# Loading quantization scales from one stored row per group instead of four copies, in a layernorm + S4 + int4 SwiGLU kernel

## The chip, the core and the metric

The kernel runs on one core of one Trainium2 chip. The metric is the device time of one execution in microseconds; for the kernel before the median of 3 runs is 1449.33 us (1448.25 to 1449.80). Engines are named as in the profile: PE is TensorE (PEld its weight loads), DVE VectorE, ACT ScalarE, POOL GpSimd, SP the engine that issues most transfers; SPq and ACTq are the instruction queues of SP and ACT. "DMA" stands for the core's 16 DMA engines together. The diff touches only how SP's loads of scales are shaped.

## The reference

The input x has 2048 rows of 1024 numbers. With xn the layernorm of a row, the result is x plus two terms: a convolution along the row with a kernel K of an S4 state space model (plus D times the row), and a SwiGLU feed-forward block whose three weight matrices are stored in 4 bits with a scale and a zero for each group of 64 inputs.

```
x = L0_attn_u
xn = _layernorm(x, axis=-1)
# dequantize: w = (nibble - zero[:, group]) * scale[:, group], GROUP = 64
g = xn @ Wg.T            # Wg, Wu: 2752 x 1024
u = xn @ Wu.T
h = silu(g) * u
ffn = h @ Wd.T           # Wd: 1024 x 2752
y = irfft(rfft(xn, 2L) * rfft(K, 2L))[..., :L] + D[0] * xn      # L = 1024
x = x + y + ffn
```

## The kernel before, in words

All matrix products are done as 2 x 2 block products with seven multiplications instead of eight (names A11, B21, T1, S3 and so on are blocks and their sums), each with operands split into a high and a low 16-bit part, so that three matmuls stand for one.

The program has two phases. **Phase A** (to about 950 us) loads and normalizes x, dequantizes the gate, up and down weights, multiplies x with gate and up, and forms h. It goes over groups g = 0 to 10 of 256 inner columns; each group has four "units" (two weight tiles t, two halves p of x), each of seven products of 12 matmuls. The split blocks of h (tensor `h_d`) and of the down weights (`w_d`) are written to DRAM. **Phase B** reads them back, multiplies them, adds the convolution and writes the output.

Weights arrive as **slabs**, numbered m = 0 to 66. A slab is two transfers issued by SP in a row: `raw`, 128 rows of 2 KB with one nibble pair per 32-bit word, and `sz`, 128 rows of 4 KB that hold 512 scales and 512 zeros. Since a group of 64 inputs lies on 32 neighbouring partitions (a nibble pair gives two inputs), 32 partitions need the same row of sz: 128 partitions need four different rows. Both transfers add 16 to the semaphore `slab_in[m % 2]`, and both users of a slab, ACT's `nibble` (line 857, the high nibble) and DVE's `dequantize` (lines 1464 to 1467, low nibble, minus zero, times scale), wait until both have come. There are two slots for slabs, so SP issues slab m only when slab m-2 is dequantized (line 349). The tail slabs (`load_tail`, the last 64 or 128 partitions of the down weights) do the same with pieces of 96, 32 and 64 rows, which hold 3, 1 and 2 rows of sz.

In `kernel(**inputs)` the host prepares the arrays. Before the change it repeats each row of scales four times (`np.repeat(t, 4, axis=-2)`), so that one sz array of a slab in DRAM has 16 rows, and for the tail 16 times (`tzd`). The load then reads each of the 16 rows for 8 partitions.

The order of the work is written out by hand, for each engine by itself; no planner sets it. Around one group g, SP goes through `load_down(g, 0)`, `load_gate(2g+2)`, `load_up(2g+2)`, `load_down(g, 1)`, `load_gate(2g+3)`, `load_up(2g+3)`, with the stores of `h_d` (line 384) and `w_d` (line 390) between them; one of these stores waits for POOL, which makes the low parts. What the prediction speaks of on ACT is this stretch of one group:

```
silu_second(n + 1); h_high(g, 1, A11); snap_s1(n + 2)
up_nibble(2 * g + 2)      # line 857: waits for the slab's raw and sz
w_high(2 * g + 2, B11)    # line 882
snap_s5(n + 2)            # line 930
...
snap_u2(n + 2)            # line 936: PE's fifth product of the unit waits for it
```

A `snap` copies a PSUM bank that PE needs again. `load_wd(j, k1)` on ACT (lines 974 to 979) waits for stores of `w_d` and then issues loads for phase B; behind it on ACT stand the last splits of h and w (`h_high`, `d_high`). The first product of the convolution waits for `kshift`, which SP loads at line 572.

Of the kernel before, what the change touches and what calls it, by code (L numbers as in the profile page):

```python
# [99 lines left out]
def slab_tail(kh, half):  # L100
    return slab_gate(21) + 1 + 2 * half + kh
# [38 lines left out]
def s4_plus_int4_swiglu(nc, x_d, raw_gate, raw_up, raw_v, raw_down, raw_tail,  # L140
# [7 lines left out]
    with ctx:  # L148
        def sem(name):
            return ctx.enter_context(nc.semaphore(name))  # L150
# [101 lines left out]
        slab_in = [sem(f"slab_in{i}") for i in range(2)]  # L252
# [84 lines left out]
        def _(sp):  # L337
# [8 lines left out]
            def load_slab(m, words, scales):  # L346
                slot = m % 2
                if m >= 2:
                    sp.wait_ge(deq_done, m - 1)
                sp.dma_start(raw[:, slot, :], words).then_inc(slab_in[slot], 16)  # L350
                sp.dma_start(sz[:, slot, :, :].rearrange("p z w -> p (z w)"),
                             scales[:, None, :].broadcast_to((16, 8, 1024))).then_inc(slab_in[slot], 16)

            def load_gate(t):
                if t == 21:
                    load_slab(slab_gate(t), raw_v, sz_v)
                else:
                    load_slab(slab_gate(t), raw_gate[t], sz_gate[t])

            def load_up(t):  # L360
                load_slab(slab_up(t), raw_up[t], sz_up[t])
# [4 lines left out]
            def load_tail(kh, h):  # L366
                m = slab_tail(kh, h)
                slot = m % 2
                sp.wait_ge(deq_done, m - 1)
                parts = ((0, TAIL, 0), (TAIL, P, 0)) if kh == 0 else ((P - TB, P, TAIL - TB),)  # L370
                for p0, p1, row in parts:
                    n = p1 - p0
                    sp.dma_start(raw[p0:p1, slot, :], raw_tail[row:row + n, h * 512:(h + 1) * 512])\
                        .then_inc(slab_in[slot], 16)
                    z = sz_tail[h, row // 2:(row + n) // 2, :]
                    sp.dma_start(sz[p0:p1, slot, :, :].rearrange("p z w -> p (z w)"),
                                 z[:, None, :].broadcast_to((n // 2, 2, 1024))).then_inc(slab_in[slot], 16)

            def store_h(g, p, j):
                if j in E_POS:  # L380
# [60 lines left out]
            for g in range(1, NG):  # L441
# [35 lines left out]
                if g < NG - 1:  # L477
                    load_up(2 * g + 3)
                else:
                    load_tail(0, 0)  # L480
# [10 lines left out]
            for j in (S1, S2, S4):  # L491
                store_h(NG - 1, 0, j)
            load_tail(1, 0)
            store_h(NG - 1, 1, A12)
            store_w(NG - 1, T1)
            store_h(NG - 1, 1, A22)
            store_w(NG - 1, T4)
            load_tail(0, 1)
            store_h(NG - 1, 1, S1)
            load_tail(1, 1)  # L500
# [1586 lines left out]
```

## Time and profile before

| | |
|---|---|
| median of 3 runs | 1449.33 us |
| profiled execution: its own time | 1449.33 us |
| profiled execution: span of the core | 1447.5 us |
| mean granted clock of PE | 0.967 |
| busy in the span: DVE, ACT, POOL | 958.1, 464.4, 676.4 us |
| DMA: moved, mean rate | 218.09 MB, 151 GB/s |
| read from and written to DRAM | 139.64 MB, 77.34 MB |

The profiled execution took as long as the median of the runs; about 1.8 us of it lie outside the span. A granted clock of 1.00 is PE's full 2.4 GHz. "DMA share" is the mean busy share of the 16 DMA engines. Rows of a timeline give the start, the length, the engine and the line, and in brackets for how long the engine had been idle and what ended that.

### The profile page before, as it was taken

To read this page: it belongs to the slowest core of one execution; us is meant where nothing else is said; L and a number is where in the kernel's file an instruction comes from. 1 tells how busy PE (TensorE), PEld (TensorE's weight loads), DVE (VectorE), ACT (ScalarE), POOL (GpSimd) and SP (SyncE) were. 2 spreads that over 40 slices of the span, in tenths; PEclk is the share of its full clock that TensorE was granted. 3 is DMA by queue.
4 is the path that set the end of the run, shared out by engine and by line. 5 is a ranking of instruction groups with operands and counts; after the bars stand their busy time and mean duration, and the time that the engine had idled before them with its cause. 6 is when DMAs were issued, how large, how long until landed. Compare 5 with 4: busy or idle time off the path is not lost. (4 is left out here: it accounts for less than half of the span.)

```text
span 1447.5 us, 17062 instructions
## 1 busy us (share of the span) xinstructions
PE 1330.5 (92%) x6301; PEld 630.4 (44%) x6301; DVE 958.1 (66%) x1038; ACT 464.4 (32%) x825; POOL 676.4 (47%) x483
## 2 busy tenths in 40 slices
PE   2557888999999999999999999879999999999998
PEld 2434333444444444444444444334454444444444
DVE  5743489889899899999989999714253242332442
ACT  3633344444544544544545454311000000000000
POOL 4633387776777776887979797620000000000000
PEclk9878999999999999999999999989999999999999
DMA  5202164445464544454545453799436336336331
GB/s 183 89 29 73 37 176 138 152 131 167 124 182 135 164 146 153 139 172 138 171 140 170 140 153 107 277 413 316 172 105 215 110 95 231 95 110 215 111 95 58
DMA packets 165168, 218.09 MB, mean 151 GB/s; under 512 B 42204, under 2 KB 122718, under 8 KB 163166
## 3 DMA queue, kind: packets, MB, share of 16 engines
q1 hardware_dynamic: 164222, 202.79, 44.9%
q10 hardware_dynamic: 864, 14.22, 2.4%
q8 instruction: 50, 0.82, 0.2%
q14 instruction: 32, 0.26, 0.1%
HBM read 139.64 MB, written 77.34 MB: 150 GB/s over the span
## 5 line engine op out<-in xcount | busy, mean ns | idle before, releaser
L1293 PE MATMUL px<-xo,wo 128*128 128x512 f16 x2016 | 473.0, 389 | 21.5 <-ACT py L924 11.4
L1293 PEld LDWEIGHTS px<-xo,wo 128*128 128x128 f16 x2016 | 200.3, 100 | 270.3 <-issue 35.8
L660 POOL TENSOR_TENSOR wo<-wf,wo 128x512 f16<-128x512 f32 x147 | 235.1, 1609 | 76.4 <-ACT wo L882 76.4
L679 POOL TENSOR_TENSOR hs<-hf,hs 128x512 f16<-128x512 f32 x154 | 209.9, 1369 | 112.7 <-ACT hs L917 112.5
L1293 PE MATMUL pz<-xo,wo 128*128 128x512 f16 x1008 | 232.4, 380 | 0.0
L1381 PE MATMUL px<-wd,hr 128*128 128x512 f16 x1056 | 232.3, 379 | 0.0
L1381 PEld LDWEIGHTS px<-wd,hr 128*128 128x128 f16 x1056 | 102.2, 98 | 118.7
L1293 PEld LDWEIGHTS pz<-xo,wo 128*128 128x128 f16 x1008 | 99.0, 98 | 119.0 <-issue 1.6
L1913 DVE SCALAR_TENSOR_TENSOR acc<-px,acc 128x512 f32<-128x512 f32 x32 | 22.1, 690 | 154.0 <-PE px L1381 132.8
L917 ACT ACTIVATE hs<-hf 128x512 f16<-128x512 f32 x154 | 94.5, 621 | 90.0 <-DVE hf L1556 41.5
L882 ACT ACTIVATE wo<-wf 128x512 f16<-128x512 f32 x147 | 90.9, 621 | 97.8 <-DVE wf L1467 81.8
L1293 PE MATMUL py<-xo,wo 128*128 128x512 f16 x504 | 117.4, 383 | 0.0
L1381 PE MATMUL pz<-wd,hr 128*128 128x512 f16 x528 | 116.6, 379 | 0.0
L1466 DVE TENSOR_TENSOR wf<-wf,sz 128x1024 f32<-128x1024 int32 x63 | 112.9, 1792 | 3.3 <-ACT wf L857 1.1
L669 POOL TENSOR_TENSOR ds<-wf,ds 128x512 f16<-128x512 f32 x73 | 111.5, 1528 | 3.5 <-ACT ds L903 3.5
L1467 DVE SCALAR_TENSOR_TENSOR wf<-wf,sz 128x1024 f32<-128x1024 f32 x63 | 111.0, 1762 | 2.2
L684 POOL TENSOR_TENSOR u<-u,s 128x512 f32<-128x512 f32 x42 | 61.9, 1474 | 51.2 <-ACT u L942 51.0
L1293 PEld LDWEIGHTS py<-xo,wo 128*128 128x128 f16 x504 | 49.9, 99 | 61.0 <-issue 3.5
L1381 PEld LDWEIGHTS pz<-wd,hr 128*128 128x128 f16 x528 | 51.0, 98 | 58.6
L1242 ACT ACTIVATE xc<-ctmp 128x512 f16<-128x512 f32 x8 | 5.0, 629 | 218.2 <-DVE ctmp L1938 218.2
L1247 ACT ACTIVATE us<-ctmp 128x512 f16<-128x512 f32 x16 | 10.1, 629 | 185.7 <-DVE ctmp L1958 185.7
L1464 DVE TENSOR_SCALAR wf<-raw 128x512 int32<-128x512 int32 x63 | 67.7, 1075 | 0.0
(217 smaller groups left out, 1407.6 us busy)
## 6 DMA issues: line engine op xcount, KB each, us to landing
h_d<-hs SPq DMA_DIRECT2D x154, 256.0 KB, 2.5
hr<-h_d SPq DMA_DIRECT2D x56, 704.0 KB, 4.3
w_d<-ds SPq DMA_DIRECT2D x73, 256.0 KB, 2.1
wd<-w_d ACTq DMA_DIRECT2D x4, 2816.0 KB, 15.2
sz<-in_sz_gate SPq DMA_DIRECT2D x21, 512.0 KB, 5.1
sz<-in_sz_up SPq DMA_DIRECT2D x21, 512.0 KB, 5.0
sz<-in_sz_down SPq DMA_DIRECT2D x20, 512.0 KB, 5.2
xc_d<-xo SPq DMA_DIRECT2D x8, 1024.0 KB, 7.6
```

What stands on the lines that cost most here:

```text
L660: pool.tensor_tensor(w_dest(t, j, 1), w_place_of(j), w_dest(t, j, 0), ALU.subtract).then_inc(wlo_done, 1)
L669: pool.tensor_tensor(d_dest(q)[:, 1, :], d_place_of(g, j), d_dest(q)[:, 0, :], ALU.subtract)\
L679: pool.tensor_tensor(hs[:, j, :, 1, :], h_place_of(p, j), hs[:, j, :, 0, :], ALU.subtract)\
L684: pool.tensor_tensor(u3[:, :], u3[:, :], s5[:, :], ALU.add).then_inc(u2_done, 1)
L882: act.activation(w_dest(t, j, 0), w_place_of(j), ACT.Copy).then_inc(whi_done, 1)
L917: act.activation(hs[:, j, :, 0, :], h_place_of(p, j), ACT.Copy)\
L1293: done = pe.matmul(bank[:, :], wo[t % 2][:, j, wp, k * P:(k + 1) * P], xo[p][:, j, xp, k, :], start=(j in (0, 3) and k == 0 and wp == 0 an ...
L1381: done = pe.matmul(bank[:, :], hr[slot][:, k, hp, :], wd[j][:, k, wp, :], start=(OPENS[j] and k == 0 and hp == 0 and wp == 0), stop=(k == ...
L1464: link(dve.tensor_scalar(q[:, 1, :], r, 15, None, ALU.bitwise_and))
L1466: link(dve.tensor_tensor(w, q, sz[:, slot, 1:2, :].broadcast_to((P, 2, 512)), ALU.subtract))
L1467: dve.scalar_tensor_tensor(out=w, in0=w, scalar=WS, in1=sz[:, slot, 0:1, :].broadcast_to((P, 2, 512)), op0=ALU.mult, op1=ALU.mult).then_in ...
L1913: dve.scalar_tensor_tensor(out=part, in0=banks[BANK[j]][s][:, :], scalar=1.0 / (WS * HS), in1=part, op0=ALU.mult, op1=ALU.add).then_inc(ac ...
```

## The change

The host no longer repeats the rows of scales: the sz array of a slab has 4 rows in DRAM instead of 16, the tail's has 3 instead of 48. The load of a slab reads each of the 4 rows for 32 partitions, where it read each of 16 rows for 8 partitions. What arrives in SBUF is the same, 128 rows of 4 KB, and so is the count of transfers and their order. In the tail, the piece of 96 partitions has 3 outer rows instead of 48, that of 64 partitions 2 instead of 32, that of 32 partitions 1 instead of 16.

```
-                             scales[:, None, :].broadcast_to((16, 8, 1024))).then_inc(slab_in[slot], 16)
+                             scales[:, None, :].broadcast_to((4, 32, 1024))).then_inc(slab_in[slot], 16)
...
-                    z = sz_tail[h, row // 2:(row + n) // 2, :]
+                    z = sz_tail[h, row // 32:(row + n) // 32, :]
...
-                                 z[:, None, :].broadcast_to((n // 2, 2, 1024))).then_inc(slab_in[slot], 16)
+                                 z[:, None, :].broadcast_to((n // 32, 32, 1024))).then_inc(slab_in[slot], 16)
...
-    zg, zu, zd, sz_v = (np.repeat(t, 4, axis=-2) for t in (zg, zu, zd, sz_v))
-    tzd = np.repeat(tzd, 16, axis=-2)
```

No instruction of any engine moves, comes or goes; PE, DVE, ACT and SP have the same rows in the same order.

## Rows read from the trace of the kernel before

**Rows 1.** The profile's page, engines: busy time, share of the span, instructions.

```profile
PE 1330.5 (92%) x6301; PEld 630.4 (44%) x6301; DVE 958.1 (66%) x1038; ACT 464.4 (32%) x825; POOL 676.4 (47%) x483
```

**Rows 2.** Table by windows: stretch, length, busy by engine, PE's clock, DMA share, GB/s.

```profile
397.66:475.48 77.82, 74.90 (x342) 33.61 (x341) 69.08 (x64) 37.77 (x72) 55.77 (x40) 0.98 0.49 149
774.80:847.60 72.80, 72.69 (x338) 32.82 (x337) 66.14 (x50) 36.27 (x65) 60.79 (x40) 1.00 0.52 156
925.00:1000.00 75.00, 58.21 (x244) 25.12 (x242) 29.10 (x34) 16.64 (x29) 23.36 (x19) 0.86 0.97 362
```

**Rows 3.** Transfers by issue: KB of each, median us from issue to landing.

```profile
sz<-in_sz_up SPq DMA_DIRECT2D x21, 512.0 KB, 5.0
...
angle<-in_angle SPq DMA_DIRECT2D x8, 128.0 KB, 3.8
...
dft<-in_dft SPq DMA_DIRECT2D x1, 128.0 KB, 3.0
...
cs<-in_small SPq DMA_DIRECT2D x1, 8.0 KB, 2.7
kpad<-krow SPq DMA_DIRECT2D x1, 4.0 KB
```

**Rows 4.** Table by windows, two stretches of the start, columns as in rows 2.

```profile
12.00:15.00 3.00, 1.90 (x8) 1.58 (x8) 2.93 (x7) 2.09 (x2) 0.83 (x1) 1.00 1.01 242
15.00:19.00 4.00, 0.94 (x5) 0.89 (x5) 3.97 (x4) 0.00 (x0) 3.84 (x4) 1.00 1.03 410
```

**Rows 5.** Timeline of the start: SP, ACT and PE.

```profile
2.14 0.68 SPq L351 DMA_DIRECT2D sz<-in_sz_gate  x1
...
9.80 1.28 ACT L857 ACT_TABLE_LOAD   x1 [9.80 <-DMA sz<-in_sz_gate]
...
13.10 1.95 PE L1269 MATMUL pv<-ident,xa 128*128 128x128 f32 x8 [13.10 <-ACT xa L843]
```

**Rows 6.** The view of waits: engine and line, what ended it: us, times, longest.

```profile
ACT wf L857 <- DMA sz<-in_sz_up: 9.5, 6, 2.8
```

**Rows 7.** Timeline of one late group (g = 8): SP, ACT, PE.

```profile
774.84 0.55 SPq L351 DMA_DIRECT2D sz<-in_sz_up  x1
...
780.42 0.72 ACT L857 ACTIVATE wf<-raw,below 128x512 int32<-128x512 uint8 x1 [2.08 <-DMA sz<-in_sz_up]
782.81 0.63 ACT L882 ACTIVATE wo<-wf 128x512 f16<-128x512 f32 x1 [1.68 <-DVE wf L1467]
...
784.87 0.59 ACT L936 ACTIVATE u<-px 128x512 f32<-128x512 f32 x1
...
785.60 2.75 PE L1293 MATMUL px<-xo,wo 128*128 128x512 f16 x12
```

**Rows 8.** Timeline of two earlier groups: ACT and PE at 210 us, SP and PE at 400 us.

```profile
207.38 0.72 ACT L857 ACTIVATE wf<-raw,below 128x512 int32<-128x512 uint8 x1 [2.76 <-DMA sz<-in_sz_up]
...
212.50 1.67 PE L1293 MATMUL px<-xo,wo 128*128 128x512 f16 x7 [2.34 <-ACT u L936]
...
397.66 0.55 SPq L351 DMA_DIRECT2D sz<-in_sz_up  x1
...
410.78 1.46 PE L1293 MATMUL px<-xo,wo 128*128 128x512 f16 x6
```

**Rows 9.** Timeline of SP at the tail slabs.

```profile
908.03 0.60 SPq L376 DMA_DIRECT2D sz<-in_sz_tail  x1
...
911.12 0.60 SPq L376 DMA_DIRECT2D sz<-in_sz_tail  x1
...
914.67 4.97 SPq L390 DMA_DIRECT2D w_d<-ds  x2
```

**Rows 10.** The chain that ended last, where phase A ends: start, length, what.

```profile
919.31 2.01 DMA w_d<-ds
...
921.42 0.33 ACTq L978
...
961.74 12.88 DMA kshift<-kpad
```

## The prediction, written before the changed kernel was run

> **What bounds the kernel now.** I read the page first, then a table by windows, the waits, and timelines where a wait touches a transfer of scales. The reader sees in [rows 1] that PE is busy 92% of the span, and in [rows 2] that in a late group of phase A it is busy 72.69 of 72.80 us: PE bounds there, and DVE (66.14 us) is close behind. In a middle group PE has 74.90 of 77.82 us, so some 3 us of air. The DMA engines are half busy in both (0.49 and 0.52) and nearly full (0.97) only where phase A passes into phase B. So a transfer matters in four places: where the start waits for it, where an instruction of ACT ahead of PE's banks waits for it, where it delays another transfer on the same engines, and in the passage between phases. The waits say how near that is: ACT already waits 6 times, 9.5 us in all, for the scales of an "up" slab [rows 6].
>
> **What the change can do.** It adds and removes no instruction and no byte. Each of the 67 slabs still brings 512 KB of scales (less in the tail). All that differs is how the source is described: 4 outer rows instead of 16, and a region in DRAM a quarter as large. Every priced term below comes from one question: over how many of the 16 DMA engines is a transfer dealt whose source has four outer rows?
>
> The two ends are 16 engines, as now, and 4, one for each outer row. No large transfer with few outer rows is in the trace. A weak hint is in [rows 3]: the 8 KB load with 128 outer rows has a landing time (2.7 us), the 4 KB store `kpad<-krow` with 8 outer rows has none, as if it posted other completions than the rest. The work of one engine must be a whole part of both sides if it is to be cut by rows, and four rows cut no further than into four. I take 4.
>
> The Trainium skill states this as a rule ("DMA: Bandwidth & Descriptors", section "Why a DMA increments its semaphore by 16 and not by 1"): a transfer runs on the largest number of engines up to 16 that divides the slowest dimension of both sides, which would be 4 for a slab and 3 and 2 for the pieces of the tail. No run shown here tests it yet, and it speaks against this change.
>
> **How long the load then takes.** 512 KB on 4 engines are 128 KB each. For the speed of an engine there are two rows, both with the DMA engines full [rows 4]: 410 GB/s while x is loaded (25.6 GB/s each) and 242 GB/s in a stretch that is mostly scales (15.1 each). So the scales are now read at a lower rate when 16 engines read 64 KB of DRAM together: 2.2 us a load, or 1.3 us at the full rate. On 4 engines the load takes 128 KB / 25.6 = 5.1 us if each engine runs free, 8.7 us if it keeps the low rate. I take 5.1: the low rate seems to come from many engines crowding on a small region, and four ask for 102 GB/s only, under the 242 that the region gave. `angle` points the same way: 16 engines read one and the same 1 KB row 128 times, and that landed in 3.8 us against 3.0 for a plain load of that size [rows 3], so rereading a row costs little. Landing is now 5.0 us after issue [rows 3]. Without its own 2.2 us that leaves 2.8, so a load lands 2.8 + 5.1 = 7.9 us after issue; 11.5 us at the low rate.
>
> **Start.** ACT's first work, the nibbles of slab 0, waits for its scales until 9.80 us, and everything (normalize, then PE's first transposes at 13.10) stands behind it [rows 5]. The load grows from 2.2 to 5.1 us, +2.9. As it shares the queue with loads of x that are on all engines, the four engines start it no later than now and the others no longer matter; I take +2.5 us (low rate: 8.7 - 2.2 = +6.5). The second tile of x is queued behind the scales on those four engines and comes about as late, so nothing is added by it. Nothing in the first 200 us gives this back: PE waits there for chains that begin at this point. Term: **+2.5**.
>
> **The up slab of even tiles, once in each of nine groups.** These are the slabs that ACT waits for. Take the late group [rows 7]: issue at 774.84, ACT's nibble at 780.42, then w_high at 782.81, which waited for DVE and not for the nibble, then up to snap_u2 at 784.87, and PE's product begins at 785.60 when that is over. Here PE hangs on ACT with no slack. The nibble may start as late as 782.81 - 0.63 = 782.18, that is 7.3 us after issue, without moving anything. With 7.9 PE loses 0.6 us in such a group; I count three (g = 7 to 9), **+1.8**. In the middle group the product starts 410.78 - 397.66 = 13.1 us after issue [rows 8]; what stands between nibble and product is 784.87 + 0.73 - 782.18 = 3.4 us in rows 7 and about 1 us more there (three short activations on angles), so the nibble may come 8.7 us after issue: nothing lost at 7.9. At 207.38 ACT's nibble is 2.8 us late already and PE waits 2.34 us for snap_u2 [rows 8]; the load adds 2.9 more there, but this stretch hangs mostly on DVE, and I count **+0.5**. No other slab of phase A is named as a releaser [rows 6], beside slab 0. At the low rate the same sums are 4.2 us in four late groups, 2.8 in four middle ones and 3 early: 17 + 11 + 3 = 31.
>
> DVE takes the same slab a little after ACT and waits for the nibble; a few tenths late, it finds them again before its next wait on PE.
>
> **The passage to phase B.** This is where a delay comes in by the queue. At 908.03 the scales for 96 partitions are issued, at 911.12 those for 64 [rows 9]. With 3 and 2 outer rows these go to 3 and 2 engines, again 32 rows of 4 KB for each. The first lands at 908.03 + 7.9 = 915.9. The second cannot start on its engines before that, with a 256 KB store between (16 KB on an engine, 0.6 us), and ends at 915.4 + 0.6 + 5.1 = 921.1 or so. On the same engines five 256 KB stores of h_d and w_d stand behind it (`load_tail(1, 1)` is followed by five stores in SP's program), 0.6 us each: 924.3. The last of them is the store that is issued near 919.3 and lands 2.0 us later, at 921.3 [rows 10]; 0.6 of these are its own transfer, and of the other 1.4 some come behind it, so I put its landing at 925.3. It is on the chain that ends last: ACT waits for it ahead of its loads at 921.42, behind which stand the last splits, then stores of SP and at last kshift, issued at 961.74, for which PE waits. So this store lands some 4 us later, and the end of the kernel with it: **+4.0** (low rate +11). What hides such a delay elsewhere, stores and slabs that nobody waits for yet, is gone here. After 925 no scales are loaded, so phase B itself stays as it is.
>
> A second rule of the Trainium skill bears on this (the same page, section "Queues, rings and completion order"): each DMA engine takes the descriptors of one queue in their order, so a store cannot pass the scales ahead of it. Without such an order the term would be under 1 us.
>
> **Sum.** 2.5 + 0.5 + 1.8 + 4.0 = 8.8 us on the profiled execution's 1449.33 us, which is also the median: **1458 us**, 0.6% slower. A change within 0.2% (2.9 us) counts as none, about what a measurement of this kernel can tell.
>
> **The rivals.**
> (1) Four engines at the low rate, 15.1 GB/s each: a nibble 11.5 us after issue, past the limit of 7.3 in the late and 8.7 in the middle groups. 6.5 + 31 + 11 = 48, **1498 us**. For it: the scales are now slow, and a region a quarter as large could be slower still. Against: four engines ask for less than half of what the region gave.
> (2) Four engines, but swallowed: the load lands within 7.3 us and the stores of the tail pass or have slack; only the start stays, **1452 us**. For it: the air of 3 us in middle groups. Against: PE's 72.69 of 72.80.
> (3) The transfer is dealt over 16 engines in spite of its four rows. Then every load is as before: **1449 us**.
> (4) The other side, faster: 16 engines and a source of 16 KB that is read at 410 instead of 242 GB/s. Each load lands 0.9 us sooner: 0.9 at the start, up to 0.28 in the late groups (PE's 785.60 is that much after the end of the product before it), and 1 in the passage: about 2.5 to 3 us, **1446.5 us**. It decides only if both hold.
>
> **How the numbers follow.** Forecast 0.64; rival 1 0.11, rival 2 0.11, rival 3 0.10, rival 4 0.04. Forecast and rival 1 are slower by over 0.2%, of rival 2 about three quarters: 0.84. Same: rival 3 and the rest of 2, 0.12. Faster: 0.04. The forecast's own range is 1453 to 1468 (the late groups' limit at 7.3 us makes each further half microsecond of landing cost some 2 us, and the tail is unsure by 3). To leave out no more than 2 in 10, the range takes in rival 2 and part of the way to rival 1: 1451 to 1480.
>
> **What would show it.** The landing time of sz goes from 5.0 to about 7.9 us (4.1 or 5.0: rivals 4 and 3; over 10: rival 1). ACT's first nibble begins 2.5 us later, PE's first transposes near 15.6. ACT's waits on scales of up slabs grow from 9.5 us in 6 to some 25 to 30 us in 9 or more. PE's idle time ahead of L1293, released by ACT's u, appears in late groups. The store of w_d near 920 takes 6 us to land instead of 2. In phase B the time from the first kshift matmul to the end is unchanged. A span that grows in phase B, or loads that land as before, would prove me wrong.

## The result

The changed kernel takes **1475.81 us** (median of 4 runs, 1473.37 to 1476.86), against 1448.79 us for the kernel before in the same comparison (4 runs, 1447.69 to 1449.80). The ratio is 1.0184, 95% interval 1.0167 to 1.0202: 27.0 us slower. The forecast had the sign, and the range (1451 to 1480) held the time, but its 1458 us stood for a loss of 8.8 us, a third of the real one.

The profile after, as its page shows it (span, engines, and two of the costliest groups; before: [rows 1]):

```profile
span 1470.6 us, 17062 instructions
PE 1337.2 (91%) x6301; PEld 632.9 (43%) x6301; DVE 962.1 (65%) x1038; ACT 462.3 (31%) x825; POOL 678.0 (46%) x483
L1293 PE MATMUL px<-xo,wo 128*128 128x512 f16 x2016 | 477.0, 391 | 31.9 <-ACT u L936 19.3
```

This execution took 1472.47 us, its span is 23.1 us longer than before, and its granted clock was 0.968 against 0.967. Busy times hardly moved (PE +6.7 us); the rest of the loss is waiting. PE's idle time ahead of its largest group was 21.5 us before, with ACT's `py` as the main releaser; now it is 31.9, of which 19.3 hang on ACT's `u`, line 936.

The view of transfers, for the lines that answer to [rows 3] (KB of each, median us from issue to landing):

```profile
h_d<-hs SPq DMA_DIRECT2D x154, 256.0 KB, 4.6
w_d<-ds SPq DMA_DIRECT2D x73, 256.0 KB, 3.9
sz<-in_sz_up SPq DMA_DIRECT2D x21, 512.0 KB
...
angle<-in_angle SPq DMA_DIRECT2D x8, 128.0 KB, 5.7
```

The scales have no landing time any more, as `kpad<-krow` had none [rows 3]. The hint stays a weak one: `raw`, whose shape did not change, has lost its landing time too, and it shares the semaphore `slab_in` with the scales. So a missing time alone does not tell which transfer has fewer engines; the DMA share below does. And much of what SP issues beside the scales lands later, though its shape is as before: `angle` 5.7 us instead of 3.8, the stores of h 4.6 instead of 2.5, those of w 3.9 instead of 2.1.

The waits that the change touches (engine and line, what ended the wait: us, times, longest):

```profile
ACT wf L857 <- DMA sz<-in_sz_up: 38.4, 10, 6.5
...
PE px L1293 <- ACT u L936: 19.3, 12, 5.4
ACT L857 <- DMA sz<-in_sz_gate: 18.4, 1, 18.4
DVE stats L1443 <- DMA xa<-in_x: 17.6, 2, 11.5
...
ACT ds L903 <- DMA w_d<-ds: 11.9, 1, 11.9
```

Before, these were 9.5 us in 6 [rows 6], 9.7 in 8, 9.8 for the first slab, 8.9 in 2, and for the last line nothing.

**Where the time goes, in three places.** The issue of one and the same transfer shows by how much the program is late. It is late by 8.6 us after the start (third slab at 30.38 us, 21.75 before), by 9.9 in a middle group (407.53 against 397.66, [rows 8]), by 13.4 in the late group (788.28 against 774.84, [rows 7]), by 16.2 at the tail (924.27 against 908.03, [rows 9]), and by 22.3 when kshift is issued (984.07 against 961.74, [rows 10]). From there to the end it grows by only 0.8. These are differences of two single profiles. About 1 us of them is not the change's: the stretch from one even up slab's `raw` to the next took 76.97 us before (475.01 to 551.98) at a granted clock of 1.00, and 78.14 after (485.14 to 563.28) at 0.98; experiment 8, whose even up slabs are as before, needs 77.84 there, also at 0.98.

*The start*, timeline of SP, ACT and PE, answering to [rows 5]:

```profile
2.12 0.73 SPq L351 DMA_DIRECT2D sz<-in_sz_gate  x1
...
5.04 11.82 SPq L344 DMA_DIRECT2D xa<-in_x  x4
18.45 1.28 ACT L857 ACT_TABLE_LOAD   x1 [18.45 <-DMA sz<-in_sz_gate]
21.74 1.95 PE L1269 MATMUL pv<-ident,xa 128*128 128x128 f32 x8 [21.74 <-ACT xa L843]
```

The first scales arrive 8.65 us later than before (ACT starts at 18.45 instead of 9.80, [rows 5]), not 2.5. SP needs 11.82 us to issue four loads of x (2.06 before), as if there were no room for them. The table by windows (stretch, length, busy by engine, PE's clock, DMA share, GB/s) shows why, answering to [rows 4]:

```profile
6.00:9.00 3.00, 0.00 (x0) 0.00 (x0) 2.78 (x7) 0.00 (x0) 0.00 (x0) 1.00 1.05 234
9.00:11.00 2.00, 0.00 (x0) 0.00 (x0) 0.22 (x2) 0.00 (x0) 0.91 (x2) 1.00 1.02 215
12.00:15.00 3.00, 0.00 (x0) 0.00 (x0) 0.00 (x0) 0.00 (x0) 0.00 (x0) 1.00 1.06 184
...
21.00:24.00 3.00, 1.95 (x8) 1.58 (x8) 2.93 (x7) 1.73 (x2) 1.20 (x1) 1.00 0.25 102
24.00:29.00 5.00, 2.26 (x11) 2.26 (x12) 4.93 (x5) 0.00 (x0) 4.84 (x5) 1.00 0.26 105
```

From 21 to 29 us slab 1's scales run alone: a DMA share of 0.25 to 0.26 and 102 to 105 GB/s, that is 4 engines of 16 at 25.6 GB/s each. So here both halves of the forecast's central step hold, the number of engines and their rate. But in the three stretches shown between 6 and 15 us, with the loads of x beside the scales, all 16 engines read as busy and together move only 184 to 234 GB/s.

*The late group*, timeline of ACT and PE, answering to [rows 7]:

```profile
788.28 0.57 SPq L351 DMA_DIRECT2D sz<-in_sz_up  x1
...
796.83 0.72 ACT L857 ACTIVATE wf<-raw,below 128x512 int32<-128x512 uint8 x1 [5.07 <-DMA sz<-in_sz_up]
797.46 0.61 ACT L882 ACTIVATE wo<-wf 128x512 f16<-128x512 f32 x1
...
799.49 0.58 ACT L936 ACTIVATE u<-px 128x512 f32<-128x512 f32 x1
...
800.22 2.10 PE L1293 MATMUL px<-xo,wo 128*128 128x512 f16 x9 [1.30 <-ACT u L936]
```

The nibble starts 796.83 - 788.28 = 8.55 us after the issue. That is 1.25 us past the forecast's limit of 7.3, and PE stands still for 1.30. In this group the limit was right to a tenth of a microsecond, the landing was not.

*The passage*, the chain that ended last (start, length, what), answering to [rows 10], and ACT's wait in it:

```profile
929.45 11.46 DMA w_d<-ds
...
967.35 10.65 SPq L568
978.10 5.93 SPq L572
984.07 13.54 DMA kshift<-kpad
```

```profile
941.00 0.63 ACT L903 ACTIVATE ds<-wf 128x512 f16<-128x512 f32 x1 [11.95 <-DMA w_d<-ds]
```

A store of w_d issued at 929.45 (before at 912.39, ahead of the pair at 914.67 in [rows 9]) takes 11.46 us. ACT has to write its next high part into the buffer that this store reads, and waits 11.95 us for it. Before, ACT stood idle for 4.60 us at the same place, and it was DVE that ended it, so the store costs some 7.4 us more:

```profile
912.39 0.61 SPq L390 DMA_DIRECT2D w_d<-ds  x1
...
917.42 0.63 ACT L903 ACTIVATE ds<-wf 128x512 f16<-128x512 f32 x1 [4.60 <-DVE wf L1499]
```

### The profile page after: what moved, and what is told of

The parts are those of the page before. It is cut to its first block, busy times and chain, and to the rows that moved or that the text cites. A ratio compares the mean times of both kernels' runs of the same rounds, so it can differ in the third digit from the quotient of the medians.

```text
span 1470.6 us, 17062 instructions
## 1 busy us (share of the span) xinstructions
PE 1337.2 (91%) x6301; PEld 632.9 (43%) x6301; DVE 962.1 (65%) x1038; ACT 462.3 (31%) x825; POOL 678.0 (46%) x483
## 4 chain that ended last, share of the span: by engine, by line
PE 39%; DVE 5%; DMA 4%; POOL 4%; SPq 2%; issue 2%; ACT 1%; ACTq 0%; DVEq 0%
PE px L1381 15%; PE pz L1381 8%; PE pv L1408 5%; PE px L1293 4%; PE py L1381 4%; DMA sz<-in_sz_up 2%; PE pz L1293 2%; POOL wo L660 2%; DVE wf L1466 1%; POOL hs L679 1%; DMA kshift<-kpad 1%; DMA w_d<-ds 1%; POOL ds L669 1%; DVE wf L1464 1%; SPq L568 1%
## 5 line engine op out<-in xcount | busy, mean ns | idle before, releaser
L1293 PE MATMUL px<-xo,wo 128*128 128x512 f16 x2016 | 477.0, 391 | 31.9 <-ACT u L936 19.3
L1913 DVE SCALAR_TENSOR_TENSOR acc<-px,acc 128x512 f32<-128x512 f32 x32 | 22.1, 691 | 153.0 <-PE px L1381 125.5
```

The source lines that it names most:

```text
L1293: done = pe.matmul(bank[:, :], wo[t % 2][:, j, wp, k * P:(k + 1) * P], xo[p][:, j, xp, k, :], start=(j in (0, 3) and k == 0 and wp == 0 an ...
```

## The experiments

Each ran on one chip with its batch. The kernel before measured 1450.26 us in the first batch (the first four), 1449.88 in the second (the next four) and 1450.62 in the third. "Over before" is the difference of medians within the batch. The changed kernel itself ran beside a kernel before of 1448.79 us, so a term taken from "over before" is up to 1.8 us larger than the plain difference of the two changed kernels' medians; where it matters both are given. Two of the kernels (experiments 1 and 3), alike but for the tail, reached the tail at 919.02 and 914.94 us in their profiles; single profiles thus differ by some 4 us there, and terms are taken from medians where there are any.

### 1. The two first slabs from 16 rows

```
-                             scales[:, None, :].broadcast_to((4, 32, 1024))).then_inc(slab_in[slot], 16)
+                if m < 2:
+                    rows = repeated[:, None, :].broadcast_to((16, 8, 1024))
+                else:
+                    rows = scales[:, None, :].broadcast_to((4, 32, 1024))
...
```

> The changed kernel, but slabs 0 and 1 load their scales from 16 stored rows as before. Theory A (the trace of after: slab 0's scales on four engines land at 18.4 us instead of 9.8, and the whole program starts that much later): ACT's first nibble is back near 9.8 us and the time falls by 8 to 9 us, from 1475.8 to about 1467. Rival (the delay of the start is swallowed by waits later in phase A, and the loss is made elsewhere): the time falls by under 4 us.

Measured: 1466.33 us (1464.59 to 1469.33), ratio 1.0108 [1.0090, 1.0127], 16.1 us over before. Against the 27.0 of the changed kernel the start is worth some 11 us (9.5 by the medians alone), about four times the forecast's term. The nibble is back at 9.68 us. The late groups wait as in the changed kernel (40.7 us in 10).

### 2. The tail from as many rows as before

```
-                    z = sz_tail[h, row // 32:(row + n) // 32, :]
+                    z = sz_tail48[h, row // 2:(row + n) // 2, :]
...
-                                 z[:, None, :].broadcast_to((n // 32, 32, 1024))).then_inc(slab_in[slot], 16)
+                                 z[:, None, :].broadcast_to((n // 2, 2, 1024))).then_inc(slab_in[slot], 16)
```

> The changed kernel, but the four tail slabs load their scales as before (48, 32 and 16 outer rows). Theory A (the passage loses because stores of w_d stand behind tail scales on two and three engines; ACT waits 11.9 us for one of them): that wait is gone and the time falls by 7 to 8.5 us, to about 1468. Rival (the passage is late because all stores and loads of h and w are slower on four crowded engines): it falls by under 3 us.

Measured: 1466.02 us, ratio 1.0105 [1.0089, 1.0120], 15.8 over before: the passage is worth some 11 us too (9.8 by the medians alone), more than the 7 to 8.5 expected. ACT's wait for w_d is not gone, but it falls from 11.95 to 4.26 us, less than the 4.60 for which ACT stood there before:

```profile
933.29 0.63 ACT L907 ACTIVATE ds<-wf 128x512 f16<-128x512 f32 x1 [4.26 <-DMA w_d<-ds]
```

SP's pair of w_d stores takes 4.64 us (4.97 before, [rows 9]) and not 11.63, and from the tail's first scales to kshift it is 53.1 us (924.25 to 977.34) against 59.8 in the changed kernel and 53.7 before.

### 3. Start and tail together

Both edits above in one kernel.

> The changed kernel with both the first two slabs and the tail slabs loaded as before; the other 61 slabs read four rows. Theory A: the two gains add, 16 us, to about 1460, and what is left over the kernel before (some 10 us) is the up slab of each group, where ACT waits 2.7 to 5.5 us. Rival (they overlap: one passage hides the other): over 1464.

Measured: 1456.33 us (7 runs, 1453.98 to 1459.32), ratio 1.0041 [1.0029, 1.0053], 6.1 over before. Start and passage are worth 20.9 us together, and 22.1 as the sum of both alone: they add. About 6 us are left for all the other slabs, where some 10 were expected.

### 4. 128 stored rows

```
-                             scales[:, None, :].broadcast_to((4, 32, 1024))).then_inc(slab_in[slot], 16)
+                sp.dma_start(sz[:, slot, :, :].rearrange("p z w -> p (z w)"), scales).then_inc(slab_in[slot], 16)
...
+    zg, zu, zd, sz_v, tzd = (np.repeat(t, 32, axis=-2) for t in (zg, zu, zd, sz_v, tzd))
```

> All scales are stored 128-fold in DRAM (each row 32 times; the tail too), so a load has 128 outer rows and a source of 512 KB; same bytes into SBUF. Theory A (with 16 engines everything is as before): 1449. Theory B (in the kernel before the scales came at 242 instead of 410 GB/s because of the small source or of how 16 rows are dealt over the engines, and 128 rows cure both): landing falls from 5.0 to about 4.1 us, ACT's 9.5 us of waits for up slabs shrink, the start is 1 us sooner; 1446 to 1448. Rival: a source four to thirty-two times larger costs more DRAM traffic and lands later, over 1450.

Measured: **1445.33 us** (1444.80 to 1447.97), ratio 0.9965 [0.9952, 0.9978]. It is the fastest kernel of this study, 4.9 us under the kernel before, and faster than the 1446 to 1448 of theory B. Landing and windows:

```profile
sz<-in_sz_up SPq DMA_DIRECT2D x21, 512.0 KB, 3.9
```

```profile
6.00:9.00 3.00, 0.00 (x0) 0.00 (x0) 2.93 (x8) 1.03 (x1) 0.00 (x0) 1.00 1.03 421
9.00:12.00 3.00, 0.41 (x2) 0.45 (x3) 1.53 (x4) 2.77 (x4) 0.91 (x2) 1.00 1.02 401
12.00:15.00 3.00, 1.54 (x8) 1.14 (x6) 2.93 (x7) 0.57 (x1) 2.35 (x2) 1.00 1.04 414
```

In the stretch that ran at 242 GB/s before [rows 4] the engines now move 414, with the same bytes into SBUF and eight times as large a source. The transfers stand elsewhere in time now that they are faster, so it counts that no stretch from 6 to 15 us is under 401: the scales of both first slabs are loaded at the full rate.

### 5. One stored row for all 128 partitions

Every partition reads row 0 of its slab's scales; the scales of the other three groups of 64 inputs are left out.

```
-                             scales[:, None, :].broadcast_to((4, 32, 1024))).then_inc(slab_in[slot], 16)
+                             scales[0:1, :].broadcast_to((P, 1024))).then_inc(slab_in[slot], 16)
```

> Every load of scales reads one stored row (4 KB) for all of its partitions, with 128, 96, 64 or 32 outer rows; the scales of the other groups are left out, so the output differs, the work and the bytes into SBUF do not. Theory A (what made the scales slow before, 242 against 421 GB/s with 128 stored rows, is how 16 outer rows are dealt over the engines and where each engine then writes): landing near 4.0 us, start at 8 us and 1445 us as with 128 stored rows. Theory B (the small source is what is slow, many engines on few addresses): landing 5 us or more, and 1449 or above.

Measured: 1447.67 us (10 runs), ratio 0.9986 [0.9977, 0.9995], between the times of the two theories; first nibble at 8.6 us.

```profile
6.00:9.00 3.00, 0.00 (x0) 0.00 (x0) 2.69 (x6) 0.41 (x1) 0.00 (x0) 1.00 1.00 354
9.00:11.00 2.00, 0.00 (x0) 0.00 (x0) 0.30 (x3) 1.99 (x3) 0.92 (x2) 1.00 1.04 417
12.00:15.00 3.00, 1.86 (x8) 1.46 (x8) 2.93 (x8) 0.90 (x1) 2.02 (x2) 1.00 1.03 415
```

Sixteen engines that all read one 4 KB row of DRAM move 354 GB/s from 6 to 9 us, less than the 421 of experiment 4, and 415 to 417 in the later stretches. So a small source costs a little, but it is not what held [rows 4] to 242 GB/s. What is left as the cause is how the 128 partitions are dealt out to the engines.

### 6. Four outer rows from a large source

```
-                             scales[:, None, :].broadcast_to((4, 32, 1024))).then_inc(slab_in[slot], 16)
+                             scales[:, 0:32, :]).then_inc(slab_in[slot], 16)
...
+    zg, zu, zd, sz_v, tzd = (np.repeat(t[..., None, :], 33, axis=-2) for t in (zg, zu, zd, sz_v, tzd))
```

> As the changed kernel, four outer rows for a slab (3, 2 and 1 in the tail), but each outer row is 32 stored rows of its own, 132 KB apart: a source of over 512 KB instead of 16 KB. Theory A (the four engines and where they write decide): nothing changes, ACT's first nibble near 18.4 us and 1475. Theory B (four engines are slow at the start because they crowd on 16 KB): the first nibble at 12 to 13 us and 1468 or less.

Measured: 1474.81 us, ratio 1.0180 [1.0165, 1.0195], the first nibble after 16.9 us, 40.2 us of waits on up slabs in 10. With four outer rows the loss is there whatever is read. The nibble is 1.6 us sooner here than at 18.45, but in experiments 2 and 11, whose starts are those of the changed kernel, it comes at 17.1 and 17.5 us, so little of that can be the source's. Together with experiment 7, where the source is the small one and the engines are 16, this puts the loss down to the number of engines.

### 7. Stored once, loaded in four transfers

```
-                sp.dma_start(sz[:, slot, :, :].rearrange("p z w -> p (z w)"),
-                             scales[:, None, :].broadcast_to((4, 32, 1024))).then_inc(slab_in[slot], 16)
+                for i in range(4):
+                    sp.dma_start(sz[32 * i:32 * i + 32, slot, :, :].rearrange("p z w -> p (z w)"),
+                                 scales[i:i + 1, :].broadcast_to((32, 1024))).then_inc(slab_in[slot], 16)
...
```

The tail is cut up in the same way, and the counts that ACT and DVE wait for (`slab_arrived`) take in the added transfers.

> Scales stored once, as in the changed kernel, but a slab's scales come by four transfers of 32 partitions, each from one row with 32 outer rows (the tail by 4 and 2 such transfers). Theory A (the number of outer rows of a transfer sets the engines): 32 outer rows give 16 engines, so the slow loads are gone; each transfer costs SP some 0.6 us of issue, and a piece of 32 partitions may be written slower than one of 128. Expected 1447 to 1455. Rival (a source that is not repeated in DRAM is slow by itself): near 1475.

Measured: 1450.11 us (10 runs), ratio 0.9998 [0.9988, 1.0008].

```profile
sz<-in_sz_up SPq DMA_DIRECT2D x84, 128.0 KB, 3.2
```

```profile
12.00:15.00 3.00, 1.76 (x8) 1.58 (x8) 2.63 (x6) 2.23 (x2) 0.69 (x1) 1.00 1.07 238
```

The host's repeat can be dropped without a loss, if each transfer still has 16 or more outer rows. The rate in this stretch is 238 GB/s, under 60% of the 414 with which 128 rows over 128 partitions went.

The Trainium skill ("SBUF — State Buffer", section "Door 1: The DMA port swizzle") says that the bandwidth of a transfer hangs on how many of SBUF's 16 ports its partitions reach, and by its bit pattern 32 neighbouring partitions reach 8. 238 against 414 GB/s agrees in kind.

### 8. Only what ACT waits for from 16 rows

Slabs 0 and 1, the up slabs of the even tiles from tile 2 on, slab 9 (the up slab of tile 3) and the tail go from 16 rows; the other slabs stay with four. Slab 9 is the one whose nibble waits at 207.38 in [rows 8].

```
+                if m < 2 or (m >= 6 and m % 6 == 0) or m == 9:
+                    rows = repeated[:, None, :].broadcast_to((16, 8, 1024))
```

> The changed kernel with slabs 0, 1, 9, every sixth slab from 6 on (the up slab of even tiles) and the tail loaded from 16 rows; the other 50 slabs read four rows on four engines. Theory A (of the 6 us left with start and tail restored, all are lost where ACT waits for the up slab of even tiles): the time is that of the kernel before, 1449 to 1451. Rival (slower stores of h and w behind the other slabs cost too): 1453 or more.

Measured: 1449.52 us (10 runs), ratio 1.0003 [0.9992, 1.0013]. The last 6 us are those slabs. The stores still land late (h_d 3.5 us, w_d 3.4), most slabs still come on four engines, and neither costs anything that this measurement can tell (the interval leaves room for 1.9 us).

### 9. The second tile of x held back

```
+            sp.wait_ge(slab_in[0], 32)
```

ahead of the second tile's first loads of x; the four-row loads stay. As SP issues in order, everything behind this wait is held back with them: slab 1 and the other tiles of x too.

> As the changed kernel, but SP waits until slab 0's scales have landed before it issues the loads of x of the second tile (the transfers of the first tile's x stand ahead of both, as before). Theory 'crowded start': the four-engine load of slab 0's scales took some 10 us because loads of x ran on the same engines beside it, for slab 1's, which ran alone, needed about half of that. With the second tile's x held back, ACT's first nibble pass, which waited 18.4 us for the scales, waits 12 to 15 us instead, and the span falls by 2 to 5 us below 1470.6 unless the late x of the second tile (first statistics later than 20.7 us) becomes the wait that counts. Theory 'four engines are slow on a cold start whatever runs beside': the wait stays at 17.5 to 18.5 us and the span stays or rises.

Measured: one run, 1469.13 us, span 1467.3. The timeline of the start and its windows:

```profile
13.45 1.28 ACT L858 ACT_TABLE_LOAD   x1 [13.45 <-DMA sz<-in_sz_gate]
```

```profile
6.00:9.00 3.00, 0.00 (x0) 0.00 (x0) 2.58 (x5) 0.00 (x0) 0.00 (x0) 1.00 0.29 98
9.00:11.00 2.00, 0.00 (x0) 0.00 (x0) 0.41 (x4) 0.00 (x0) 0.91 (x2) 1.00 0.25 88
```

Alone, the same load lets ACT start at 13.45 instead of 18.45. Against 9.80 before [rows 5] that is +3.65 us, near the forecast's 2.9 for the longer transfer; the other 5.0 us (3.7 against the 17.1 of experiment 2, which starts alike) are crowding by what SP issues behind it, the loads of x above all. Which of these transfers does it, the edit does not tell apart. Even alone the load is no faster than 88 to 98 GB/s here, some 22 to 24 for each of four engines and not 25.6. It is no cure: x now comes late itself, and the span gains 3.3 us, which is within what single runs of the changed kernel differ by (1473.37 to 1476.86).

### 10. 32 rows of four partitions

```
-                             scales[:, None, :].broadcast_to((4, 32, 1024))).then_inc(slab_in[slot], 16)
+                             scales[:, None, :].broadcast_to((32, 4, 1024))).then_inc(slab_in[slot], 16)
...
+    zg, zu, zd, sz_v, tzd = (np.repeat(t, 8, axis=-2) for t in (zg, zu, zd, sz_v, tzd))
```

> Each row of scales is stored 8 times and a load has 32 outer rows of 4 partitions (the tail likewise, a quarter of its partitions). Three layouts were measured: 16 outer rows, each fanned out over 8 partitions, moved 242 GB/s in the stretch where the scales of the start run alone; 128 outer rows moved 414 GB/s; four transfers of 32 outer rows over 32 partitions each 238 GB/s. Theory 'neighbouring partitions': the rate is held down when each engine writes to neighbouring partitions at a time; 32 outer rows of 4 neighbours still do so, so the rate is between 240 and 300 GB/s, the landing 4.5 to 5.0 us, and the time 1449 to 1451 us. Theory 'number of outer rows': what counts is how finely the rows are dealt out; with 32 the rate is 350 to 415 GB/s, the landing 3.9 to 4.5 us, and the time 1445 to 1447 us.

Measured: 1447.34 us (10 runs, 1445.92 to 1451.03), ratio 0.9983 [0.9972, 0.9993]. The profiled execution is the slowest of the ten.

```profile
12.00:15.00 3.00, 1.66 (x8) 1.26 (x6) 2.93 (x7) 0.70 (x1) 2.23 (x2) 1.00 1.03 412
```

```profile
sz<-in_sz_gate SPq DMA_DIRECT2D x21, 512.0 KB, 5.6
sz<-in_sz_up SPq DMA_DIRECT2D x21, 512.0 KB, 4.8
...
sz<-in_sz_tail SPq DMA_DIRECT2D x2, 384.0 KB
...
sz<-in_sz_tail SPq DMA_DIRECT2D x2, 256.0 KB, 4.3
...
sz<-in_sz_tail SPq DMA_DIRECT2D x2, 128.0 KB
```

The rate turns between 16 and 32 outer rows: 412 GB/s, as the second theory had it, and the first theory, "neighbouring partitions", falls as I had put it. But the landings are 4.8 and 5.6 us where that theory wanted 3.9 to 4.5, and why is open; the time is 2 us above that of 128 rows, just outside what it wanted. What in the dealing of 16 rows of eight partitions holds the rate down is open as well: no view shows which engine writes where.

The tail lines show the rule on engines once more. Its pieces have 24, 16 and 8 outer rows here, and only the one with 16 has a landing time. The Trainium skill ("DMA: Bandwidth & Descriptors", section "Why a DMA increments its semaphore by 16 and not by 1") gives the largest number up to 16 that divides the outer dimension: 12, 16 and 8. The rows agree as far as they go: they show which pieces stand apart, not on how many engines they ran.

### 11. Stores ahead of the last tail load

```
-            load_tail(1, 1)
...
+            load_tail(1, 1)
```

The first line stands ahead of the stores `store_h` and `store_w` of T3, the second behind them.

> As the changed kernel, but the second transfer of the tail's scales of the second tile is issued behind the last stores of h and w instead of ahead of them. Theory 'stores behind the tail load': in the changed kernel ACT waited 11.9 us for the slot of ds because the store of w_d issued at 929.45 us stood behind four-engine tail loads; with the store ahead this wait falls to 1 to 5 us, the last store of w_d is issued 5 to 9 us earlier than 942.9, and the time is 1467 to 1471 us (5 to 9 us below the changed kernel). Theory 'the loads themselves are what is late': the tail's scales, now landing later still, hold back the last slabs by as much, and the time stays within 2 us of 1475.8.

Measured: 1473.35 us (1471.73 to 1476.44), ratio 1.0165 [1.0140, 1.0189], 22.7 over before; the changed kernel is 27.0 over. From the chain, and from ACT's timeline:

```profile
928.09 8.53 DMA w_d<-ds
...
938.60 5.57 DMA w_d<-ds
```

```profile
936.70 0.63 ACT L903 ACTIVATE ds<-wf 128x512 f16<-128x512 f32 x1 [6.99 <-DMA w_d<-ds]
...
944.26 0.81 ACTq L978 DMA_DIRECT2D wd<-w_d  x2
```

ACT waits 7.0 us instead of 11.95, not the 1 to 5 expected: the 96-partition piece, on three engines, is still ahead of the store. And the loads of phase B, which ACT issues behind its wait for the last stores, come at 944.26, only 0.7 us sooner than in the changed kernel (944.99): the last store, which landed in 2.01 us in the changed kernel, now takes 5.57, and the piece that I moved stands ahead of it. So the order within the queue shifts the wait. My reading is that the 11 us of experiment 2 are lost because the few engines have that much to carry, in whatever order; no run shows this by itself. Neither theory's time was met: 1473.35 lies 2.5 us under the changed kernel (4.3 by "over before"), just outside the second one's 2.

## Why the prediction was right and wrong

**Number of engines: right.** Four for a slab. A DMA share of 0.25 when a slab runs alone and experiment 6 show it, and the tail lines of experiment 10 agree. Rivals 3 and 4 fall with it, and rival 2 with the time.

**Rate of an engine: right alone, wrong in company.** 25.6 GB/s each was taken over 15.1, and 102 to 105 GB/s for a lone slab is just that (88 to 98 for slab 0 in experiment 9). The reason given for it, that the old 242 GB/s came from crowding on a small region of DRAM, was wrong: experiment 5 reads a smaller region at 354 GB/s and then 415. The right number came from the wrong reason. The rate was then used where the slab does not run alone.

**Start: the step that failed most, +2.5 against some 11 us in the times (9.5 by the medians alone) and 8.65 in the first nibble.** The step "the four engines start it no later than now and the others no longer matter" was false. Experiment 9 splits it: 3.65 us are the longer transfer, 5.0 (or 3.7) what is issued behind it, the loads of x above all. These get slower themselves (the second tile's first statistics are at 20.69, 11.97 before). Rival 1 had priced the start at +6.5 for a low rate; in this stretch it was nearer than the forecast.

**Up slabs: the mechanism right, the landing too early, 2.3 us against 6.1.** A nibble 8.5 to 9.0 us after issue instead of 7.9 puts each late group 1.2 to 1.7 us past the limit instead of 0.6, and there were four such groups, where I had counted three; PE waited 0.83, 1.09, 1.30 and 1.74 us in them, where it had waited 0.55 in the first of them before. The middle group of [rows 8], limit 8.7, lost nothing, as forecast: at 407.53 the slab is issued, its nibble is at 416.32 (8.79 us), and PE's product begins 13.1 us after issue as in [rows 8]. What the extra 0.6 to 1.1 us are was not tried; loads of raw and stores of h, which share the engines, are the candidates. The wait at 207.38, which the forecast counts among the slabs of even tiles, belongs to slab 9, of an odd one. PE's wait behind it grew from 2.34 to 5.43 us, but soon after the program is 9.5 us late (an up slab at 329.44, 319.90 before), no more than the 9.6 ahead of that wait (173.63, 164.01 before), so the term of 0.5 was not too small.

**Passage: the queue right, the store wrong, +4.0 against 11 us in the times (about 7 in the profiles: 23.6 at the last w_d store, 942.88 against 919.31, less 16.2 at the tail).** I followed the last store, which lands in 2.0 us as before. The one that counts is two stores earlier: it holds the buffer of ACT's next split, and behind that stand the remaining splits and the loads of phase B. The forecast did not look at it.

**Phase B: right.** From the issue of kshift to the end the lateness grows by 0.8 us.

The Trainium skill's rule that an outer dimension under 16 confines a transfer to at most that many engines ("DMA: Bandwidth & Descriptors", section "Rules for kernel authors") names the fault of this change; the slab alone at a share of 0.25 agrees.

## What to carry to other kernels

Shape a load so that its outermost dimension is a multiple of 16, even where the source repeats, and try 32 or 128 before 16 (here 1447.34 and 1445.33 us against 1450.62 and 1450.26 beside them); if a repeated source is to be stored once, cut the transfer at the repeats instead. When a load loses engines, don't price it alone: look at which transfers of the same queue share its few engines, since they slow too, and at which buffer each of them frees. And a wait that is already the last in its group (here 9.5 us in 6 [rows 6]) needs its slack read to a tenth of a microsecond, for half a microsecond more of landing, four times over, is 2 us.

## What the runs showed of the hardware that I had not expected

- All 16 engines read as busy while they moved 184 to 234 GB/s, when a four-engine load and plain loads of x shared them; the four engines alone moved 102 GB/s at a share of 0.25, and 88 in experiment 9. SP's issue of the next four loads then took 11.82 us instead of 2.06.
- From 12 to 15 us of the start the engines moved 242 GB/s when the scales came by 16 outer rows, 412 by 32 and 414 by 128; 128 outer rows out of a single 4 KB row still made 415 there, and 354 from 6 to 9 us.
- Four transfers of 128 KB in place of one of 512 KB, 238 GB/s, cost the kernel nothing (0.9998 [0.9988, 1.0008]).
- Stores of h that take 3.5 us to land instead of 2.5 (experiment 8) cost nothing that shows through the whole of phase A; a single store of w_d that took 11.46 us where the phases meet held up everything behind it.
